# Two opening blocks of 256 rows, and a planner with thresholds of its own for each block

## The chip, the cores and the metric

The kernel runs on one core of one Trainium2 chip. The time is device microseconds of one execution, the median of three runs. The profile is that of one further execution.

## The reference

A recommendation tower for a batch of 2048 rows, all in float32. 32 embedding tables give 32 vectors of 64 values to each row. For each of the 496 pairs of fields a matrix of its own, 64 by 64, stands between the two vectors, and the 496 numbers per row go, with 16 dense values, through three layers.

```
e = stack([tbl_f[ids[:, f]] for f in range(32)], axis=1)     # 2048 x 32 x 64
i, j = triu_indices(32, k=1)                                 # 496 pairs
z = sum(einsum('bpd,pde->bpe', e[:, i], W) * e[:, j], -1)    # 2048 x 496
h = concatenate([z, dense_ctx], axis=1)                      # 2048 x 512
h = relu(h @ W_top1 + b_top1)                                # 512
h = relu(h @ W_top2 + b_top2)                                # 256
y = h @ W_top3                                               # 2048 x 1
```

## The kernel before

The batch is cut into five blocks of 128, 384, 512, 512 and 512 rows (`WIDE`, L23; `SUBS` counts their units of 128 rows). Two fields at a time form a "pair" of 128 columns, so there are 16 pairs, numbered 0 to 15.

**Gathering.** GpSimd gathers rows of the tables, 128 rows of one table per instruction (L646): 2 instructions a pair for each unit of 128 rows, 512 in all, in the order of blocks and pairs. Pairs 0 to 3 of a block go to one of two `kept` buffers, the others to a ring of four slots (`raw`, `RAWS` = 4): a slot is filled again once the pair in it has been turned.

**Turns.** TensorE transposes a landed pair into the bank `side` (L708), and ScalarE (ACT) copies it to `x` (L897). `x` has one place per pair, so a pair of the next block is turned only when the present block has used its place for the last time.

**Products.** A *near* step multiplies one pair, transposed, by the weights of up to four field pairs (L731, L732; L722 to L728 for the pairs of fields inside a pair, called own) and has as many columns as the block has rows. VectorE multiplies the result in PSUM by the other pair's values (L999), into `prods`. The own steps read shuffled copies of `x` (`mixed`), which SyncE makes by DMA. There are 76 nears in a block and 44 in the last. A *cross* step takes 128 rows of a pair n of 4 or more as the stationary operand and 512 columns of weights for the four kept pairs (L745, L746), 12 for each 128 rows of the batch; VectorE multiplies by the kept rows (L1008), and the 16 sums over 64 values are shared: 12 by ACT (L911), 4 by VectorE (L1040). The last block has 32 *mirror* steps too (L758, L1023), which GpSimd adds up (L658).

**Sums and layers.** Four nears are summed over partitions at a time by a burst of 16 matmuls (L776). The three layers of a block are seven or thirteen *pieces* (L810, L814, L821), which are made in the middle of the next block; the last block's stand at the end. Weights come in 16 chunks over SyncE's queue, chunk n of 4 and up after the turn of pair n - 4.

**The order.** Nothing decides at run time: `schedule()` writes the order of each engine's work when the kernel is built. It walks through the steps of a block (nears, crosses, mirrors) and keeps running times `pe`, `dve`, `act`, `pool` by costs written into it. `behind = dve - pe` (L299) is how much work VectorE has in hand. Ahead of every step a loop asks whether a job is put in: a burst of sums, a piece of the layers or a turn. `late` (L303) counts how many nears over five wait to be summed and is -9 in block 0; `slow` (L305) is by how many pieces the block lags behind an even spread of them, and -9 in block 0 too. `LAG` is the time that the planner lets pass between the end of TensorE's work and the start of VectorE's or ACT's. The planner's left ring has three slots (`RING`), so TensorE can be at most three steps ahead of VectorE.

Of the kernel before, what the change touches and what calls it, by code (L numbers as in the profile page):

```python
# [19 lines left out]
H1, H2 = 512, 256  # L20


WIDE = [128, 384, 512, 512, 512]  # L23
BLOCKS = len(WIDE)
FROM = [sum(WIDE[:t]) for t in range(BLOCKS)]
SUBS = [n // P for n in WIDE]

# [18 lines left out]
NEAR, GROUP, late = [], [], []  # L46
for n in range(1, PAIRS):
    more = [(m, n) for m in (range(n) if n < KEPT else range(KEPT, min(n, HELD)))]
    if n == HELD - 1:
        more, late = more[:3], more[3:]  # L50
# [45 lines left out]
PSLOTS = 7  # L96
# [1 line left out]
AHEAD = 3  # L98
CSLOTS = 4

LAG = 0.25
RAWS = 4

MSLOTS = 4
# [33 lines left out]

PARTS = [2 if WIDE[t] == BANK and t < BLOCKS - 1 else 1 for t in range(BLOCKS)]
PIECES = [[(o, h) for o in range(MLPS) for h in range(1 if o == MLPS - 1 else PARTS[t])] for t in range(BLOCKS)]  # L140
# [11 lines left out]
def schedule():  # L152
# [6 lines left out]
    pool, pe, dve, act, side, kind = 4.0, 0.0, 0.0, 0.0, 0.0, None  # L159
# [4 lines left out]
    def change(to):  # L164
        nonlocal pe, kind
        if kind != to:
            pe += {"x": 0.16, "z": 0.12}.get(to, 0.2)
        kind = to
# [13 lines left out]
    def take(wide):  # L182

        nonlocal act, side
        act = max(act, pe + LAG) + 0.2 + wide / 1200
        side = act + 0.1

    def turn(where):
# [5 lines left out]
        pe += 0.112 * SUBS[g // PAIRS]  # L194
        take(WIDE[g // PAIRS])
        turned.append(pe)
# [22 lines left out]
    def sums(where):  # L219
# [10 lines left out]
        change("z")  # L230
        pe += 1.706 * WIDE[t] / BANK
        bursts += 1
# [4 lines left out]
    for t in range(BLOCKS):  # L237
        here = []
        order.append(here)
        near, far, mirror, todo = 0, 0, 0, list(PIECES[t - 1]) if t else []  # L240
        crossed = t == 0
        last, last_near = {}, {}

        for j, p in enumerate(NEAR_OF[t]):
# [12 lines left out]
        def may_turn():  # L257
            g = len(turned)
            if g >= BLOCKS * PAIRS or g // PAIRS > t + 1 or pe < landed[g] + AHEAD:
                return False  # L260
            n = g % PAIRS
            return g // PAIRS == t or near > last_near[n] and len(here) > last.get(n, 0) + 3 \
                and (n < KEPT or far >= (n - KEPT + 1) * SUBS[t])

        for i in range(STEPS[t]):
# [3 lines left out]
            can_near = p is not None and ready > GROUP[p]  # L269
# [13 lines left out]
            while not (can_near or can_far or can_mirror) or not can_near and near < NEARS[t] \  # L283
# [6 lines left out]
                can_near = near < NEARS[t] and ready > GROUP[NEAR_OF[t][near]]  # L290
                can_far = far < CROSSES[t] and ready > KEPT + far // SUBS[t]
            if t == LAST and i == STEPS[t] - 2:
                jobs.setdefault(where, []).append(("second", 0))
                change("x")
                pe = max(pe, folded[-1], side) + 0.45
                take(WIDE[t])

            while True:
                behind = dve - pe  # L299
                pending = NSTART[t] + near - BURST * bursts  # L300
                may_sum = pending >= BURST and near_done[BURST * bursts + 3] < pe + 0.3

                late = pending - 5 if may_sum and t else -9  # L303
                made = len(PIECES[t - 1]) - len(todo)
                slow = (i + 4) * (len(PIECES[t - 1]) + 0.5) / STEPS[t] - made if todo and crossed and side <= pe else -9  # L305
                if pending >= PSLOTS and can_near or late >= 0 and behind > 2.2 - 0.5 * late and late >= slow:
                    if may_turn() and side <= pe:
                        turn(where)
                    sums(where)
                elif not crossed and bursts >= NSTART[t] // BURST and side <= pe \  # L310
                        and len(act_done) >= CSTART[t] and act_done[CSTART[t] - 1] < pe:

                    sum_dve(where, sum(c[0] == t for c in for_dve), 0)
                    jobs.setdefault(where, []).append(("fourth", t - 1))
                    change("x")
                    pe += 0.112 * SUBS[t - 1]
                    take(WIDE[t - 1])
                    crossed = True
                elif slow > 0 and behind > 2.2 - 0.7 * slow or slow > 2:
                    make(where)  # L320
                elif may_turn() and side <= pe and behind > 1.8:
                    turn(where)
                else:
                    break
# [3 lines left out]
            if u >= RING and left_done[u - RING] + 0.1 > pe:  # L328
                pe = left_done[u - RING] + 0.2

            start, k = max(dve, pe + 0.86 + LAG), CSTART[t] + far
            choice = [(near_by - near, "near")] if can_near else []
# [5 lines left out]
            if what == "near":  # L338
                m, n = NEAR[p]
                here.append(near)  # L340
                for k in range(4 * n, 4 * n + 4) if m is None else (m, n):
                    last[k] = i
                near += 1
                pe = max(pe, ready_x[t * PAIRS + (n if m is not None else 4 * n + 3)]) \
                    + max(0.858 * WIDE[t] / BANK, 0.43)
                sum_dve(where, CSLOTS, pe + LAG)
                dve = max(dve, pe + LAG) + (2 * WIDE[t] + 66) / 960
                near_done.append(dve)
            elif what == "mirror":
                here.append(NEARS[t] + CROSSES[t] + mirror)  # L350
                pe += 0.858
                sum_dve(where, CSLOTS, pe + LAG)
                if mirror >= MSLOTS:
                    dve = max(dve, folded[(mirror - MSLOTS) // 2] + 0.1)
                dve = max(dve, pe + LAG) + 1.137
                if mirror % 2:
# [21 lines left out]


ORDER, JOBS, ACT_SUMS, DVE_SUMS, SUMMED_AHEAD = schedule()  # L380

NEAR_DONE = [[START[t] + ORDER[t].index(j) + 1 for j in range(NEARS[t])] for t in range(BLOCKS)]
# [751 lines left out]
```

## Time and profile before

| | |
|---|---|
| median of three runs | 800.62 us (800.62 to 801.89) |
| the profiled execution, its own time | 801.06 us |
| its span, from the first to the last instruction | 799.3 us |
| busy: TensorE, VectorE, ACT, GpSimd | 760.0, 651.5, 605.3, 573.1 us |

The span is what the trace covers; the time of the execution is a little longer. Matmuls overlap, and their recorded ends include the way through the array, so a TensorE that is busy all the time can still have room. GpSimd's gathers count as busy while they are issued; the rows land later.

### The profile page before, as it was taken

The numbers are of one execution on the slowest core, as the hardware profiler recorded it, in microseconds if no ns is written. First come the engines' busy times: TensorE is split into PE (matmuls) and PEld (weight loads), VectorE is DVE, ScalarE is ACT, GpSimd is POOL, SyncE is SP. The second block draws the span as 40 slices with busy tenths as digits, with TensorE's granted clock in tenths as the row PEclk, the third lists the DMA queues.
The fourth block names the chain that finished last, engine by engine and source line by source line (L and its number), as shares of the span: only waits on it lengthen the run. The fifth ranks groups of instructions, "written<-read, shape, count | busy, mean of one in ns | idle before, by whom it ended". The sixth has DMA issues, their size and how long they took to land. (4 is left out here: it accounts for less than half of the span.)

```text
span 799.3 us, 16168 instructions
## 1 busy us (share of the span) xinstructions
PE 760.0 (95%) x4468; PEld 324.2 (41%) x4468; DVE 651.5 (82%) x769; ACT 605.3 (76%) x4620; POOL 573.1 (72%) x628
## 2 busy tenths in 40 slices
PE   2788899999999999999999999999999999999998
PEld 1455444444433333333334444443434433334333
DVE  1477788989986788899898888888887999999960
ACT  1456387898867786888899888889885787978942
POOL 6777777777777777777777777777777728778830
PEclk9999999999999999999999999999999999999999
DMA  4771221111122121111222121111123100100010
GB/s 133 210 255 28 54 47 28 47 28 28 48 54 54 28 53 28 28 28 28 56 54 54 27 55 27 27 28 27 27 55 80 28 11 1 27 2 1 2 29 1
DMA packets 27435, 36.45 MB, mean 46 GB/s; under 512 B 10608, under 2 KB 13856, under 8 KB 27344
## 3 DMA queue, kind: packets, MB, share of 16 engines
q0 software_dynamic: 16384, 16.81, 10.0%
q1 hardware_dynamic: 10672, 18.50, 7.9%
q8 instruction: 36, 0.59, 0.3%
q14 instruction: 55, 0.45, 0.2%
q10 hardware_dynamic: 288, 0.10, 0.0%
HBM read 26.97 MB, written 0.01 MB: 34 GB/s over the span
## 5 line engine op out<-in xcount | busy, mean ns | idle before, releaser
L911 ACT ACTIVATE cprods<-cprods 128x64 f32<-128x64 f32 x2236 | 535.3, 244 | 12.5 <-DVE cprods L1008 12.1
L911 ACT ACTIVATION_READ_ACCUMULATOR cprods<-cprods 128x1 f32 x2236 | 424.4, 190 | 0.0
L646 POOL DMA_INDIRECT raw<-in_tbl,idx x352 | 332.9, 946 | 108.3 <-issue 105.5
L999 DVE TENSOR_TENSOR prods<-left,x 128x1024 f32<-128x1024 f32 (+2 forms) x328 | 313.7, 983 | 62.9 <-PE left L732 50.6
L731 PE MATMUL left<-x,w 64*128 64x512 f32 (+2 forms) x656 | 274.7, 524 | 7.7 <-DVE cprods L1008 6.4
L1008 DVE TENSOR_TENSOR cprods<-left,kept 128x1024 f32<-128x1024 f32 x192 | 233.6, 1220 | 50.8 <-PE left L746 45.5
L732 PE MATMUL left<-x,w 64*128 64x512 f32 (+2 forms) x656 | 275.0, 524 | 0.0
L745 PE MATMUL left<-w,x 64*128 64x512 f32 x384 | 205.1, 619 | 2.7 <-DVE cprods L1008 1.4
L746 PE MATMUL left<-w,x 64*128 64x512 f32 x384 | 205.4, 620 | 0.0
L646 POOL DMA_INDIRECT kept<-in_tbl,idx x160 | 151.5, 947 | 51.8 <-issue 48.5
L731 PEld LDWEIGHTS left<-x,w 64*128 64x128 f32 x656 | 110.1, 191 | 139.3 <-issue 77.9
L776 PE MATMUL z_sum<-prods,sel 128*32 128x512 f32 (+2 forms) x1392 | 135.8, 509 | 0.0
L732 PEld LDWEIGHTS left<-x,w 64*128 64x128 f32 x656 | 110.1, 191 | 0.0
L745 PEld LDWEIGHTS left<-w,x 64*128 64x128 f32 x384 | 64.3, 188 | 96.5 <-issue 57.0
L897 ACT COPY x<-side 128x512 f32<-128x512 f32 (+2 forms) x80 | 39.5, 494 | 69.5 <-PE side L708 69.1
L1040 DVE TENSOR_REDUCE cz<-cprods 128x4 f32<-128x256 f32 (+1 forms) x196 | 78.0, 427 | 0.4
L776 PEld LDWEIGHTS z_sum<-prods,sel 128*32 128x32 f32 x1392 | 36.0, 110 | 71.7 <-issue 44.0
L746 PEld LDWEIGHTS left<-w,x 64*128 64x128 f32 x384 | 64.3, 188 | 0.0
L658 POOL TENSOR_TENSOR raw<-raw 128x1024 f32<-128x1024 f32 (+4 forms) x40 | 41.1, 1027 | 22.5 <-DVE raw L1023 20.0
L658 POOL TENSOR_TENSOR x<-x 128x1024 f32<-128x1024 f32 (+4 forms) x40 | 41.1, 1028 | 10.0 <-DVE x L1023 7.5
L810 PE MATMUL side<-z,w 128*128 128x256 f32 (+2 forms) x192 | 47.9, 392 | 0.0
L810 PEld LDWEIGHTS side<-z,w 128*128 128x128 f32 x192 | 32.6, 190 | 23.6 <-issue 16.5
(47 smaller groups left out, 398.9 us busy)
## 6 DMA issues: line engine op xcount, KB each, us to landing
mixed<-x SPq DMA_DIRECT2D x48, 128.0 KB
raw<-in_tbl,idx POOLq DMA_INDIRECT x352
w<-in_w_pairs SPq DMA_DIRECT2D x5, 768.0 KB, 5.6
kept<-in_tbl,idx POOLq DMA_INDIRECT x160, 2.4
mixed<-x SPq DMA_DIRECT2D x16, 96.0 KB
w<-in_w_pairs SPq DMA_DIRECT2D x2, 640.0 KB, 4.0
w<-in_w_top SPq DMA_DIRECT2D x1, 1024.0 KB
w<-in_w_pairs SPq DMA_DIRECT2D x2, 448.0 KB, 3.2
```

The costliest lines, as they stand in the source:

```text
L646: pool.indirect_dma_start(rows, None, tables[2 * n + h], bass.IndirectOffsetOnAxis(ap=idx[:, i:i + 1], axis=0),).then_inc(landed, 16)
L658: nc.gpsimd.tensor_tensor(v[:, :, 0:n], v[:, :, 0:n], v[:, :, n:2 * n], ALU.add).then_inc(folded, 1)
L731: nc.tensor.matmul(left_bank(u, 0, wide), w[low, c:c + P], x_pair(t, m, low), start=True, stop=True)
L732: nc.tensor.matmul(left_bank(u, 1, wide), w[high, c:c + P], x_pair(t, m, high), start=True, stop=True).then_inc(left_ready, 1)
L745: nc.tensor.matmul(left_bank(u, 0, BANK), x[low, cols], w[low, c:c + KEPT_COLS], start=True, stop=True)
L746: nc.tensor.matmul(left_bank(u, 1, BANK), x[high, cols], w[high, c:c + KEPT_COLS], start=True, stop=True).then_inc(left_ready, 1)
L776: last = nc.tensor.matmul(z_sum[32 * g:32 * g + 32, 0:WIDE[t]], sel[:, 30 - 2 * s:62 - 2 * s], moving, start=(s == 0 and c < 2), stop=(r + ...
L810: return nc.tensor.matmul(bank, w1[:, c * H1 + j * P:c * H1 + (j + 1) * P], part(t, h, z_chunk(t, c)), start=(c == Z_ORDER[0]), stop=(c == ...
L911: last = nc.scalar.activation(one, one, ACT.Copy, accum_out=cz[:, c:c + 1])
L999: nc.vector.tensor_tensor(prods_both(q, wide), left_both(u, wide), by, ALU.mult).then_inc(prods_ready, 1)
L1008: nc.vector.tensor_tensor(cprods_segs(q, 0, SEGS).rearrange("p (a n) -> p a n", a=2), left_both(u, BANK), by.rearrange("p (a n) -> p a n", ...
L1040: last = nc.vector.tensor_reduce(cz[:, cols[e]:cols[e] + more], cprods_segs(CSTART[t] + k, e, e + more).rearrange("p (a n) -> p a n", n=D) ...
```

## The change

Blocks 0 and 1 have 256 rows each instead of 128 and 384. `LAG` is 0.15 instead of 0.25. The constants by which the planner puts in sums, pieces and turns come from a row per block of the table `PACE`; before, all blocks had (2.2, 0.5, 2.2, 0.7, 1.8, 0.0) in its terms. The number of sums, turns and steps in all is the same, and a piece of either block has 256 columns.

```diff
@@ -20,7 +20,7 @@
 H1, H2 = 512, 256
 
 
-WIDE = [128, 384, 512, 512, 512]
+WIDE = [256, 256, 512, 512, 512]
 BLOCKS = len(WIDE)
 FROM = [sum(WIDE[:t]) for t in range(BLOCKS)]
 SUBS = [n // P for n in WIDE]
@@ -98,7 +98,16 @@
 AHEAD = 3
 CSLOTS = 4
 
-LAG = 0.25
+LAG = 0.15
+
+
+PACE = [
+    (2.0, 0.3, 2.4, 0.7, 1.4, -0.6),
+    (2.2, 0.6, 2.4, 0.7, 1.6, -0.6),
+    (2.6, 0.7, 2.2, 0.5, 2.0, -0.6),
+    (2.0, 0.4, 2.8, 0.6, 2.0, 0.2),
+    (2.0, 0.2, 2.0, 0.4, 1.6, 0.0),
+]
 RAWS = 4
 
 MSLOTS = 4
@@ -239,6 +248,7 @@
         order.append(here)
         near, far, mirror, todo = 0, 0, 0, list(PIECES[t - 1]) if t else []
         crossed = t == 0
+        sums_at, sums_by, top_at, top_by, turn_at, first = PACE[t]
         last, last_near = {}, {}
 
         for j, p in enumerate(NEAR_OF[t]):
@@ -303,7 +313,7 @@
                 late = pending - 5 if may_sum and t else -9
                 made = len(PIECES[t - 1]) - len(todo)
                 slow = (i + 4) * (len(PIECES[t - 1]) + 0.5) / STEPS[t] - made if todo and crossed and side <= pe else -9
-                if pending >= PSLOTS and can_near or late >= 0 and behind > 2.2 - 0.5 * late and late >= slow:
+                if pending >= PSLOTS and can_near or late >= 0 and behind > sums_at - sums_by * late and late >= slow + first:
                     if may_turn() and side <= pe:
                         turn(where)
                     sums(where)
@@ -316,9 +326,9 @@
                     pe += 0.112 * SUBS[t - 1]
                     take(WIDE[t - 1])
                     crossed = True
-                elif slow > 0 and behind > 2.2 - 0.7 * slow or slow > 2:
+                elif slow > 0 and behind > top_at - top_by * slow or slow > 2:
                     make(where)
-                elif may_turn() and side <= pe and behind > 1.8:
+                elif may_turn() and side <= pe and behind > turn_at:
                     turn(where)
                 else:
                     break
```

## Rows read from the trace of the kernel before

**Rows 1.** The page: busy time, share of the span and instructions by engine.

```profile
...
PE 760.0 (95%) x4468; PEld 324.2 (41%) x4468; DVE 651.5 (82%) x769; ACT 605.3 (76%) x4620; POOL 573.1 (72%) x628
...
```

**Rows 2.** Busy time by stretch: TensorE, weight loads, VectorE, ACT, GpSimd; clock; DMA.

```profile
...
0.00:51.00 51.00, 31.63 (x295) 19.39 (x295) 20.72 (x44) 17.05 (x119) 35.33 (x41) 0.97 0.68 207
51.00:86.00 35.00, 30.03 (x397) 20.14 (x396) 26.00 (x57) 24.55 (x189) 26.48 (x28) 1.00 0.24 64
86.00:100.00 14.00, 12.11 (x87) 5.28 (x89) 10.49 (x12) 2.81 (x14) 10.50 (x12) 0.97 0.22 56
100.00:226.00 126.00, 124.19 (x805) 54.94 (x801) 111.21 (x137) 107.15 (x837) 95.45 (x101) 0.99 0.16 37
226.00:330.00 104.00, 100.04 (x517) 38.55 (x519) 83.85 (x90) 76.78 (x571) 78.50 (x83) 1.00 0.19 43
415.00:603.00 188.00, 188.00 (x1018) 78.10 (x1016) 161.89 (x178) 162.88 (x1248) 142.15 (x151) 1.00 0.17 39
650.00:776.00 126.00, 122.23 (x582) 46.75 (x579) 119.25 (x132) 102.88 (x830) 88.45 (x112) 1.00 0.04 10
...
```

**Rows 3.** GpSimd's timeline: start, duration, line, operation; first and last gather.

```profile
...
3.79 1.09 POOL L646 DMA_INDIRECT kept<-in_tbl,idx  x1 [3.33 <-DMA idx<-in_ids]
...
643.99 0.94 POOL L646 DMA_INDIRECT kept<-in_tbl,idx  x1 [0.30 <-issue]
...
```

**Rows 4.** Instructions by line and shape, count, busy time and mean ns; idle time before.

```profile
...
L911 ACT ACTIVATE cprods<-cprods 128x64 f32<-128x64 f32 x2236 | 535.3, 244 | 12.5 <-DVE cprods L1008 12.1 <-issue 0.3
...
L1008 DVE TENSOR_TENSOR cprods<-left,kept 128x1024 f32<-128x1024 f32 x192 | 233.6, 1220 | 50.8 <-PE left L746 45.5 <-ACT cprods L911 2.8 <-issue 0.3
...
L745 PE MATMUL left<-w,x 64*128 64x512 f32 x384 | 205.1, 619 | 2.7 <-DVE cprods L1008 1.4 <-DVE prods L999 0.5
...
L731 PE MATMUL left<-x,w 64*128 64x512 f32 x368 | 187.9, 608 | 1.2 <-DVE cprods L1008 1.2
...
L1040 DVE TENSOR_REDUCE cz<-cprods 128x4 f32<-128x256 f32 x183 | 69.4, 410 | 0.4
L999 DVE TENSOR_TENSOR prods<-left,x 128x768 f32<-128x768 f32 x72 | 66.0, 950 | 7.1 <-PE left L732 5.9 <-PE z_sum L776 0.9
...
L731 PE MATMUL left<-x,w 64*128 64x384 f32 x144 | 57.4, 510 | 0.3
...
L810 PE MATMUL side<-z,w 128*128 128x256 f32 x128 | 31.9, 392 | 0.0
...
L731 PE MATMUL left<-x,w 64*128 64x128 f32 x144 | 29.4, 322 | 6.2 <-DVE cprods L1008 5.2 <-DVE prods L999 0.7
L776 PE MATMUL z_sum<-prods,sel 128*32 128x384 f32 x304 | 28.5, 492 | 0.0
...
L999 DVE TENSOR_TENSOR prods<-left,x 128x256 f32<-128x256 f32 x72 | 27.7, 419 | 27.3 <-PE left L732 24.4 <-ACT x L897 2.8
...
L776 PE MATMUL z_sum<-prods,sel 128*32 128x128 f32 x304 | 13.1, 294 | 0.0
...
L810 PE MATMUL side<-z,w 128*128 128x384 f32 x32 | 11.4, 499 | 0.0
...
L810 PE MATMUL side<-z,w 128*128 128x128 f32 x32 | 4.6, 288 | 0.0
...
```

**Rows 5.** TensorE's timeline: start, duration, line, operation; idle time before in brackets.

```profile
...
26.39 1.06 PE L745 MATMUL left<-w,x 64*128 64x512 f32 x1
...
98.65 0.55 PE L708 MATMUL side<-ident,raw 128*128 128x128 f32 x3 [1.89 <-DMA raw<-in_tbl,idx]
...
99.93 0.84 PE L731 MATMUL left<-x,w 64*128 64x384 f32 x1
...
236.26 0.66 PE L708 MATMUL side<-ident,raw 128*128 128x128 f32 x4 [0.34 <-DMA raw<-in_tbl,idx]
...
266.18 0.66 PE L708 MATMUL side<-ident,raw 128*128 128x128 f32 x4 [1.78 <-DMA raw<-in_tbl,idx]
...
316.26 0.66 PE L708 MATMUL side<-ident,raw 128*128 128x128 f32 x4 [0.60 <-DMA raw<-in_tbl,idx]
...
```

## The prediction, made before the changed kernel was run

> **What bounds the kernel now.** I read the page first: TensorE is busy 760.0 us of a span of 799.3, VectorE 651.5 [rows 1]. That average hides stages, so next came busy time by stretches, cut where the blocks of the batch end: block 0 at 86 us, block 1 at 226, block 2 at about 415, block 3 at 603 (the last product of each width, or of each block's closing run, in VectorE's timeline) [rows 2]. The reader is to see four regimes. Up to 100 us TensorE has done 73.8 us of work and VectorE 57.2. From 100 to 226 TensorE is busy 98.6%, VectorE 88%. From 226 to 330 TensorE loses 4.0 us and from 415 to 603 nothing. From 650 to 776 both are nearly full, 122.2 and 119.3 of 126. So the start is where idle time lies, and afterwards TensorE sets the pace, with VectorE beside it at the end.
>
> The third view was GpSimd's timeline [rows 3]. The first gather starts at 3.79, the last of 512 at 643.99: (643.99 - 3.79) / 511 = 1.253 us each, without a gap to speak of. The gather is therefore a clock of its own: a pair of fields of a 128-row block needs 2 gathers (2.5 us), of 256 rows 4 (5.0), of 384 rows 6 (7.5), and rows can be used some 2 us after that. Last, the costs of each shape [rows 4] and TensorE's passes around waits [rows 5].
>
> **The change, part one: widths.** Nothing is added or removed in rows of the batch. Nears stay 76 in both blocks, only at widths 256 and 256 instead of 128 and 384; crosses go from 12 and 36 to 24 and 24; gathers and transposes from 32 and 96 to 64 and 64 128-row units. I cost each at both settings.
>
> VectorE, near products: 72 of each width take 27.7 and 66.0 us, 0.385 and 0.917 each [rows 4]. There is no row at 256 columns; the time lies between these two, and since it grows with the columns I take the middle, 0.651, by which the sum over both blocks stays what it was. TensorE, near products: per near 29.4/72 = 0.408, 57.4/72 = 0.797 and 187.9/184 = 1.021; the middle gives 0.603, the line 0.573. The 4 us between them are mostly passes of block 0 at the lower clock (below), so I take 0.573. Layers: 32 instructions at 128 and 384 columns take 4.6 + 11.4 = 16.0 us, and at 256 columns 31.9/128 = 0.249 each, so 64 take 15.9 [rows 4]: no saving, but block 0's own pieces are twice as long and fall into block 1, block 1's are shorter and fall into block 2. So the work is conserved, and the widths can gain or lose only by idle time at the start.
>
> How much can be done by when? After the change pair n lands at about 3.8 + 5.0(n + 1) + 2 us: pair 7 at 46, pair 15 at 86. Pairs 0 to 7 unlock 12 nears, 1 own step and 8 crosses. TensorE: 12 x 0.573 + 0.57 + 8 x 205.1/192 (1.068) + 8 transposes of a pair at half of 0.66 + 2 bursts of sums at about 1.1 = 6.9 + 0.6 + 8.5 + 2.6 + 2.2 = 20.8 us (a burst is 16 instructions, 0.69 at 128 and 1.50 at 384 columns). VectorE: 13 x 0.651 + 8 x (233.6/192 + 69.4/183) = 8.5 + 12.8 = 21.3 us [rows 4, 5]. From pair 8 on each arrival brings more work than its 5 us (4 nears and 2 crosses are 2.6 + 3.2 = 5.8 us of VectorE, and it grows by a near per pair), so from about 51 us the engines need not starve again in block 0. At the end of block 0, near 122 us by these rates, seven pairs of block 1 have landed; before, two or three had.
>
> Ledger of TensorE's lost time up to 226 us. Before: idle 19.4 + 5.0 + 1.9 + 1.8 = 28.1 [rows 2], plus passes at the lower clock, 72 x (0.408 - 0.349) = 4.2 for the nears of block 0 (0.349 is the line's value at 128 columns), and an estimated 3 for the crosses and the stretch after 98.65 [rows 4, 5]: 35. After: 51 - 20.8 = 30.2 until saturation, then 175 us at the 1.4% idle of the stretch from 100 to 226, 2.5: 32.7. Gain 2.4 us. The same ledger for VectorE: before, 168.4 us done by 226; after, 21.3 by 51 and the remaining 147.1 at 88.3% take 167, so 218: gain 8. TensorE is the fuller engine in that stretch, so I take a value near its own ledger: **3 us**, bounds -3.4 (the clock rival below) and +8.
>
> TensorE's clock. A wait of 1.89 us for gathered rows ends at 98.65, and behind it passes of 384 columns take 0.84 us where the mean of the shape is 0.510; that is its lower level (1.2 GHz) of two, a factor 1.65 in the recorded duration. At 26.39 a cross pass still takes 1.06 against a mean of 0.619 [rows 4, 5]. By these rows the lower level of the start is hidden behind the arrivals as long as the work of pairs 4 to 7 fits between them, and the 3 us stand. The Trainium skill (TensorE: Matmul & The Clock Gate, Part 1: The HAM clock gate) says that the slow clock is the default state and that activity lifts it. The trace agrees in that the slow passes stand at the start and behind a wait; by that rule a start with fewer instructions per microsecond keeps the slow clock for longer, and the term would be about -3 in place of +3.
>
> Other cover. ACT: 8 crosses with 12 segments at 535.3/2236 = 0.24 us each are 2.9 x 8 = 23 us against some 20 us between the landings of pairs 4 and 8 [rows 4], so ACT may hold one or two crosses back; the nears cover it. SyncE: weight chunk n waits for the turn of pair n - 4, and block 0's pairs now come every 5.0 us, so chunks are asked for at half the rate and remain ahead; the shuffled copies behind them in that queue wait for pairs that are there. GpSimd: four raw slots hold 20 us of 5.0 us pairs in place of 30 of 7.5 in block 1. Its pair 8 is gathered from 124 us and needs pair 4 turned, which landed near 111 and needs only block 0's group 15 nears behind it. If that turn came at 130, all later gathers would slip 6 us; blocks 2 to 4 run 60 us and more behind their gathers at their ends, so most of that would still be covered. I cost it at 0.
>
> **Part two: thresholds and LAG.** These move jobs among steps; the number of sums, pieces and turns stays, and in block 0 only the turn threshold (1.8 to 1.4) can act, since late and slow are -9 there. No row prices an order. What shows: TensorE idles 4.0 us from 226 to 330, of which 1.78 in one wait for gathered rows, and VectorE 6.8 us from 650 to 776 [rows 2, 5]. The bound above is a gain of 4 in block 2 and, with half of VectorE's, of 7. The bound below: in block 3 the sums' demand on VectorE's lead changes from 2.2 to 2.0 us; were each of its 19 bursts to starve VectorE by that 0.2, 3.8 us. Smaller LAG makes the planner see VectorE 0.1 us less behind, which the thresholds partly undo. I take **1 us** of gain, bounds -4 and +7.
>
> **Sum.** The profiled execution took 801.06 us, 1.76 around a span of 799.3, and lies 0.44 above the median of 800.62. 801.06 - 3 - 1 = 797.06; on the median's scale 796.6.
>
> **Rivals.**
> No difference that lasts: the start gains 3 us, but block 2 opens with few pairs landed, and its waits for gathered rows [rows 5] grow by as much, since gathers keep their time. For it: TensorE stands waiting at the landing in 4 of the turns from 236.26 to 316.26. Against: crosses are there as filler, and block 2 begins at about the same time. Time 800.
>
> Slower, by the clock: pairs 4 to 7 at the lower level. They bring 7 x 0.573 + 8 x 1.068 + 4 x 0.33 + 2.2 = 16.0 us of TensorE, at 1.65 times 26.4, against the 20 us between the landings of pairs 4 and 8: 6.4 over. That turns +4 into -2.4: 803.5. It decides if the lower level lasts beyond pair 6's landing at 41 us. For it: few instructions before 31 us. Against: from pair 4 on TensorE has work for most of each interval, and before the change the level rose soon after 26.39 in such a stretch. The same page of the Trainium skill, Part 1, would have it last.
>
> The order is worth more: the thresholds recover the idle time of block 2 and half of VectorE's at the end, 4 + 3 on top of 3: 790.6.
>
> Slower, by the order: bursts set in where VectorE's lead is too short, 4 us lost and 3 gained at the start, 801.6, or 803.5 where the start gives but 1. GpSimd stalled in block 1 would add to this one.
>
> **How the numbers follow.** Forecast (792 to 799) 0.50; order worth more 0.11; no difference 0.18; slower by the clock 0.13; slower by the order 0.08. The median tells 0.2%, 1.6 us, from no change. Faster 0.61, same 0.18, slower 0.21. The range, 788 to 804, leaves out some 5% below and 9% above; the forecast's own is 792 to 799.
>
> **What would show it.** VectorE's busy time up to 51 us near 21 as before, with TensorE at 21 to 28 rather than 31.6; no wait for gathered rows from 51 to 120; block 0 ends at 118 to 128 and block 1 at 222 to 230; gathers end at 644 still; VectorE from 650 to the end as full as now. Near passes of 256 columns with a spacing of 0.21 us from about 36 us on speak for the forecast, twice that beyond 46 for the clock rival. A last gather past 648 would mean that the raw ring stalled. I am wrong if the order of blocks 2 to 4 moves more than 5 us either way, which no row here bounds well.

## Result and profile after

The changed kernel takes 790.3 us (median of 3 runs, 789.59 to 790.71) against 800.62, a ratio of 0.9865 [0.9842, 0.9887]. Its profiled execution has a span of 788.5 us, 10.8 less than before. The gain is real and larger than forecast: 10.3 us by the medians where 4 was written. The page's row of busy time, for the kernel after:

```profile
...
PE 751.6 (95%) x4468; PEld 330.1 (42%) x4468; DVE 651.0 (83%) x769; ACT 605.0 (77%) x4620; POOL 571.6 (73%) x628
...
```

Beside [rows 1] the instructions are as many, and VectorE is busy for 651.0 us in place of 651.5; TensorE's recorded busy time falls from 760.0 to 751.6 us. The same stretches as in [rows 2], for the kernel after (TensorE, weight loads, VectorE, ACT, GpSimd; clock; DMA share; GB/s):

```profile
...
0.00:51.00 51.00, 23.55 (x122) 10.61 (x122) 14.66 (x19) 10.93 (x67) 36.12 (x42) 1.00 0.42 111
51.00:86.00 35.00, 33.49 (x288) 17.29 (x284) 30.37 (x49) 29.02 (x234) 26.46 (x29) 1.00 0.68 213
86.00:100.00 14.00, 13.25 (x114) 7.09 (x114) 12.64 (x20) 11.72 (x91) 10.43 (x12) 1.00 0.13 27
100.00:226.00 126.00, 124.28 (x1036) 70.07 (x1032) 109.16 (x161) 103.00 (x789) 95.31 (x101) 1.00 0.16 38
226.00:330.00 104.00, 103.88 (x580) 41.70 (x578) 91.68 (x100) 80.09 (x612) 78.53 (x84) 1.00 0.19 43
415.00:603.00 188.00, 188.00 (x1022) 77.90 (x1020) 160.44 (x174) 156.10 (x1188) 142.24 (x151) 1.00 0.18 39
...
```

Up to 51 us TensorE does 8.1 us less than before and VectorE 6.1 less; from 51 to 100 they make up 4.6 and 6.5. From 226 to 330 TensorE's 4.0 us of idle time are gone and VectorE does 7.8 us more. Which block gains shows in VectorE's timeline. A block ends with its last product; in the kernel after that is the product of its last own step (`prods<-left,mixed`) in each block. For the kernel after:

```profile
...
129.70 0.68 DVE L1009 TENSOR_TENSOR prods<-left,mixed 128x512 f32<-128x512 f32 x1
...
227.87 0.69 DVE L1009 TENSOR_TENSOR prods<-left,mixed 128x512 f32<-128x512 f32 x1
...
402.25 1.22 DVE L1009 TENSOR_TENSOR prods<-left,mixed 128x1024 f32<-128x1024 f32 x1
...
589.41 1.22 DVE L1009 TENSOR_TENSOR prods<-left,mixed 128x1024 f32<-128x1024 f32 x1
...
761.56 1.23 DVE L1009 TENSOR_TENSOR prods<-left,mixed 128x1024 f32<-128x1024 f32 x1 [1.49 <-issue]
...
```

Start plus duration gives the ends 130.4, 228.6, 403.5, 590.6 and 762.8. In some other kernels a cross is the last product of a block, as in block 2 of the kernel before, which ends at 412.9; there the cross counts. By this measure block 3 of the kernel before ends at 598.8, and the cuts at 415 and 603 us in [rows 2] lie behind the ends of the blocks. The table has the same for every kernel below: the end of block 1, how long blocks 1 to 4 took from the end of the block before them, the span of the profiled execution, the median and its ratio to the kernel before on the same chip, in 3 or 5 rounds. (Blocks 0 and 1 together are 512 rows in all of them, so the end of block 1 compares across widths, its duration does not.)

| kernel | end b1 | b1 | b2 | b3 | b4 | span | median | ratio [95%] |
|---|---|---|---|---|---|---|---|---|
| before | 225.9 | 139.4 | 187.1 | 185.9 | 174.7 | 799.3 | 800.62 | 1 |
| **after** | 228.6 | 98.2 | 174.9 | 187.1 | 172.2 | 788.5 | 790.3 | 0.9865 [0.9842, 0.9887] |
| e1 widths | 232.5 | 101.9 | 175.2 | 187.4 | 176.0 | 797.4 | 799.7 | 0.9986 [0.9976, 0.9995] |
| e2 thresholds | 226.0 | 141.6 | 188.4 | 184.9 | 173.0 | 797.9 | 800.27 | 0.9995 [0.9986, 1.0004] |
| e3 widths, LAG | 234.5 | 103.9 | 176.0 | 187.0 | 172.2 | 796.0 | 798.03 | 0.9967 [0.9955, 0.9979] |
| e4 no row 1 | 235.0 | 103.9 | 175.8 | 186.7 | 172.1 | 795.3 | 796.38 | 0.9946 [0.9932, 0.9959] |
| e5 row 1 only | 228.7 | 98.2 | 175.9 | 187.6 | 174.7 | 792.6 | 794.38 | 0.9918 [0.9905, 0.9932] |
| e6 old LAG | 228.2 | 98.2 | 176.3 | 186.9 | 176.8 | 793.9 | 795.81 | 0.9937 [0.9925, 0.9949] |
| e7 split pieces | 226.2 | 141.2 | 187.6 | 187.1 | 174.5 | 801.0 | 802.47 | 1.0017 [1.0008, 1.0025] |
| e8 later rows | 224.8 | 140.0 | 186.8 | 185.9 | 174.7 | 797.9 | 800.75 | 1.0 [0.999, 1.001] |
| e9 sums slope | 232.0 | 100.9 | 175.6 | 187.0 | 172.2 | 793.1 | 794.93 | 0.9928 [0.9915, 0.9942] |
| e10 busy start | 228.6 | 98.2 | 174.9 | 187.1 | 172.2 | 788.5 | 790.3 | 0.9873 [0.9858, 0.9888] |
| e11 no row 4 | 228.2 | 98.1 | 174.9 | 187.2 | 173.6 | 789.6 | 791.53 | 0.9889 [0.9873, 0.9904] |
| e12 planned best | 230.2 | 100.4 | 174.5 | 188.8 | 171.9 | 798.5 | 799.73 | 0.9988 [0.9979, 0.9997] |
| e13 late pieces | 225.8 | 139.1 | 186.8 | 185.9 | 172.5 | 796.7 | 798.46 | 0.9976 [0.9965, 0.9987] |
| e14 LAG, late pieces | 229.0 | 98.2 | 176.3 | 186.9 | 174.5 | 792.4 | 793.32 | 0.9909 [0.9893, 0.9925] |
| e15 cross first | 229.0 | 98.2 | 174.9 | 187.2 | 172.1 | 788.9 | 790.69 | 0.9872 [0.9853, 0.9891] |
| e16 short layers | 225.9 | 138.8 | 185.9 | 185.9 | 174.8 | 798.1 | 799.18 | 0.998 [0.997, 0.9991] |

So the 10.8 us of span are: block 1 ends 2.7 later, block 2 is 12.2 shorter, block 3 is 1.2 longer, block 4 is 2.5 shorter, and the rest after it is the same 25.7. A span is one execution. The executions of the kernel before, over all comparisons, took 799.4 to 802.5 us, so a difference of one or two us between two spans is weaker evidence than one between medians.

### The profile page after: what moved, and what is told of

Its sections match the earlier page's. It is cut to its first block and busy times, and to the rows that moved or that the text cites. A ratio compares the mean times of both kernels' runs of the same rounds, so it can differ in the third digit from the quotient of the medians.

```text
span 788.5 us, 16168 instructions
## 1 busy us (share of the span) xinstructions
PE 751.6 (95%) x4468; PEld 330.1 (42%) x4468; DVE 651.0 (83%) x769; ACT 605.0 (77%) x4620; POOL 571.6 (73%) x628
## 5 line engine op out<-in xcount | busy, mean ns | idle before, releaser
L1009 DVE TENSOR_TENSOR prods<-left,x 128x1024 f32<-128x1024 f32 (+1 forms) x328 | 314.3, 983 | 65.1 <-PE left L742 51.1
L741 PE MATMUL left<-x,w 64*128 64x512 f32 (+1 forms) x656 | 277.2, 523 | 3.7 <-DVE cprods L1018 3.7
L742 PE MATMUL left<-x,w 64*128 64x512 f32 (+1 forms) x656 | 277.3, 524 | 0.0
L755 PE MATMUL left<-w,x 64*128 64x512 f32 x384 | 199.6, 606 | 1.3 <-DVE cprods L1018 0.5
L756 PE MATMUL left<-w,x 64*128 64x512 f32 x384 | 200.1, 607 | 0.0
L741 PEld LDWEIGHTS left<-x,w 64*128 64x128 f32 x656 | 111.8, 188 | 136.8 <-issue 81.8
L786 PE MATMUL z_sum<-prods,sel 128*32 128x512 f32 (+1 forms) x1392 | 135.8, 508 | 0.0
L742 PEld LDWEIGHTS left<-x,w 64*128 64x128 f32 x656 | 111.8, 188 | 0.0
L755 PEld LDWEIGHTS left<-w,x 64*128 64x128 f32 x384 | 65.1, 186 | 88.6 <-issue 53.1
L907 ACT COPY x<-side 128x512 f32<-128x512 f32 (+1 forms) x80 | 39.4, 492 | 62.4 <-PE side L718 61.8
L786 PEld LDWEIGHTS z_sum<-prods,sel 128*32 128x32 f32 x1392 | 36.5, 109 | 68.8 <-issue 39.0
L756 PEld LDWEIGHTS left<-w,x 64*128 64x128 f32 x384 | 65.1, 186 | 0.0
L820 PE MATMUL side<-z,w 128*128 128x256 f32 x192 | 47.9, 392 | 0.0
L820 PEld LDWEIGHTS side<-z,w 128*128 128x128 f32 x192 | 34.5, 189 | 20.3 <-issue 16.5
```

The lines of the kernel that those rows point to most:

```text
L741: nc.tensor.matmul(left_bank(u, 0, wide), w[low, c:c + P], x_pair(t, m, low), start=True, stop=True)
L742: nc.tensor.matmul(left_bank(u, 1, wide), w[high, c:c + P], x_pair(t, m, high), start=True, stop=True).then_inc(left_ready, 1)
L755: nc.tensor.matmul(left_bank(u, 0, BANK), x[low, cols], w[low, c:c + KEPT_COLS], start=True, stop=True)
L756: nc.tensor.matmul(left_bank(u, 1, BANK), x[high, cols], w[high, c:c + KEPT_COLS], start=True, stop=True).then_inc(left_ready, 1)
L786: last = nc.tensor.matmul(z_sum[32 * g:32 * g + 32, 0:WIDE[t]], sel[:, 30 - 2 * s:62 - 2 * s], moving, start=(s == 0 and c < 2), stop=(r + ...
L820: return nc.tensor.matmul(bank, w1[:, c * H1 + j * P:c * H1 + (j + 1) * P], part(t, h, z_chunk(t, c)), start=(c == Z_ORDER[0]), stop=(c == ...
```

## Experiments

### The two halves of the change alone

e1 is the kernel before with the new widths, e2 the kernel after with the old ones.

```diff
e1: -WIDE = [128, 384, 512, 512, 512]      e2: -WIDE = [256, 256, 512, 512, 512]
    +WIDE = [256, 256, 512, 512, 512]          +WIDE = [128, 384, 512, 512, 512]
```

> Blocks of 256 and 256, with LAG 0.25 and the old thresholds in all blocks. Theory A (the widths make the gain, by the start and by a block 2 that no longer waits): the time falls by 7 to 10 us, and block 2 takes some 175 us of VectorE's timeline instead of 187. Theory B (the thresholds and LAG make the gain, the widths only the 2.4 us of the ledger up to block 1's end): 797.5 to 799, and block 2 takes 182, that is 187 less the 5 us of layers that moved to block 1. Theory C (the chip follows the planner's own running times): a fall of 6 us, to 794.5.

> Blocks of 128 and 384 as before, with LAG 0.15 and the new thresholds. Theory A: within 2 us of before, and block 2 still waits some 4 us for gathered rows. Theory B: 7 to 8 us less than before, 793, and no such waits. Theory C: 2.6 us less, 798.

Measured 799.7 and 800.27, where the kernel before took 800.74 beside them: the halves bring 1.0 and 0.5 us alone, and together they bring 10.3. Neither expectation that gives the gain to one half stands: e1 has block 2 at 175.2 us, as its theory A said, but not the time that was to follow, and e2 stays within 2 us of before, as its theory A said. The table shows why the gain can't be halved: e1 shortens block 2 by 11.9 of the 12.2 us that the change gains there, but block 1 ends 6.6 later, and blocks 3 and 4 and the rest pay 3.4 more. From e1 to the kernel after, thresholds and `LAG` take 8.9 us off the span: 3.9 by the end of block 1, 0.3 each in blocks 2 and 3, 3.8 in block 4, 0.6 behind it.

### The steps between

Relative to the kernel after: e3 has all rows of `PACE` old (so widths and `LAG`), e4 only block 1's row old, e5 only block 1's row new, e6 the old `LAG`. e9 is e3 with one number changed, the slope by which waiting sums lower their threshold in block 1.

```diff
e3: PACE: all five rows (2.2, 0.5, 2.2, 0.7, 1.8, 0.0)
e4: PACE[1]: -(2.2, 0.6, 2.4, 0.7, 1.6, -0.6)   +(2.2, 0.5, 2.2, 0.7, 1.8, 0.0)
e5: PACE[0], [2], [3], [4] -> (2.2, 0.5, 2.2, 0.7, 1.8, 0.0)
e6: -LAG = 0.15   +LAG = 0.25
e9: e3 with PACE[1] = (2.2, 0.6, 2.2, 0.7, 1.8, 0.0)
```

> Blocks of 256 and 256 and LAG 0.15, old thresholds in all blocks. Theory A: as with the widths alone, within 1.5 us. Theory B (thresholds carry it): 797 to 799. Theory C: 9.4 us less than before, 791.

> The changed kernel with the old thresholds in block 1 alone. Theory A: as the changed kernel, 790 to 792. Theory B: a good part of the gain goes, 793 to 797. Theory C: 4 us over the changed kernel, 794.5, and block 1 ends 4 to 5 us later.

> Blocks of 256 and 256, LAG 0.15, new thresholds in block 1 alone, the old ones in the other four. Theory A (the row of block 1 carries the whole of the thresholds' part): 790 to 792, as the changed kernel, with block 1 at 98 us. Theory B (the rows work together): 794 or more. Theory C (the planner's own running times): 3.4 us above the changed kernel, 793.7.

> The changed kernel with LAG 0.25. Theory A (LAG gains 3.8 us in the last block and costs 2 us in block 1, which the row of block 1 takes back): 793 to 795, with the last block at 175 to 176 us instead of 172. Theory B (LAG's effect in the last block was an accident of one order): within 1.5 us of the changed kernel. Theory C: 6.3 us above, 796.6.

> Blocks of 256 and 256, LAG 0.15, old thresholds everywhere but for one number: 0.6 for 0.5 in block 1's threshold for sums. In the plan the 22 distances between places with a burst or a piece in block 1 are then 2 to 6 steps (with the old thresholds 1 to 6, three of them 1; with the whole new row 3 to 5). Theory A (TensorE and VectorE stall where long jobs stand close together, so even spacing is the gain): block 1 takes 100 to 102 us, between 103.9 with the old row and 98.2 with the new one, and the time is 795 to 797.5. Theory B (the gain of the row lies elsewhere, in the earlier turns): block 1 at 103.9 and 798.

By medians the change is a chain of four steps: widths 1.0 (800.74 to 799.7), `LAG` 1.7 (to 798.03), block 1's row 3.7 (to 794.38), the other rows 4.1 (to 790.3). Against what was expected: e3 lies 1.7 us below e1, just outside theory A and inside B; e4 and e5 came out as B; e6 fell between A and C; e9 has block 1 as A said, with the time 0.07 us below A's range. Undone alone from the full kernel, block 1's row costs 6.1 us and `LAG` 5.5 (medians), more than they bring in the chain: the steps lean on each other.

Block 1's row acts in its own block: 103.9 us without it (e3, e4), 98.2 with it (e5, e6, after), and 100.9 with the slope alone (e9). What it does is seen in TensorE's timeline; first e3 (start, duration; L820 is a piece, L786 a burst; two L741 make a near, two L755 a cross):

```profile
...
178.69 1.99 PE L820 MATMUL side<-z,w 128*128 128x256 f32 x8
180.62 0.48 PE L741 MATMUL left<-x,w 64*128 64x256 f32 x1
...
181.25 1.07 PE L786 MATMUL z_sum<-prods,sel 128*32 128x256 f32 x16
182.25 0.69 PE L755 MATMUL left<-w,x 64*128 64x512 f32 x1
...
184.81 0.48 PE L741 MATMUL left<-x,w 64*128 64x256 f32 x1 [0.56 <-DVE cprods L1018]
...
```

and the same place in the kernel after:

```profile
...
177.01 1.07 PE L786 MATMUL z_sum<-prods,sel 128*32 128x256 f32 x16
...
180.37 1.99 PE L820 MATMUL side<-z,w 128*128 128x256 f32 x8
...
184.80 1.07 PE L786 MATMUL z_sum<-prods,sel 128*32 128x256 f32 x16
...
188.60 1.07 PE L786 MATMUL z_sum<-prods,sel 128*32 128x256 f32 x16
...
```

With the old row a piece and a burst stand 2.6 us apart with one near between them; VectorE runs dry, a cross and two nears follow at once, and TensorE then stands 0.56 us, since VectorE has not freed a place of the ring. With the new row such jobs stand 3.4, 4.4 and 3.8 us apart, and TensorE waits nowhere. Over block 1 it adds up; busy time by stretch (columns as above), e3:

```profile
...
130.59:234.53 103.94, 100.57 (x820) 55.73 (x818) 84.33 (x124) 79.26 (x602) 77.85 (x83) 1.00 0.20 38
...
```

and the kernel after:

```profile
...
130.38:228.57 98.19, 98.19 (x820) 56.41 (x818) 84.93 (x124) 79.28 (x603) 74.22 (x79) 1.00 0.17 39
...
```

Of the 5.8 us, 3.4 are idle time of TensorE that has gone, and 2.4 are shorter busy time of the same 820 instructions. VectorE's crosses from 128 to 236 us (busy, mean ns, idle time before and what ended it) in e3:

```profile
...
L1018 DVE TENSOR_TENSOR cprods<-left,kept 128x1024 f32<-128x1024 f32 x25 | 30.6, 1224 | 12.8 <-PE left L756 12.0
...
```

and in the kernel after:

```profile
...
L1018 DVE TENSOR_TENSOR cprods<-left,kept 128x1024 f32<-128x1024 f32 x25 | 30.6, 1225 | 4.7 <-PE left L756 4.3
...
```

VectorE idles 20.0 us before all its work from 128 to 236 us in e3 and 14.3 in the kernel after; the crosses have the fall, the nears do not. e9 brings 3.0 of the 5.8 us by the slope alone, which spaces bursts and pieces more evenly; which constants of the row bring the rest was not taken apart.

e4 shows one thing more, GpSimd's queue of waits from 140 to 165 us (waited for: us in total, times, longest):

```profile
...
POOL raw L656 <- PE side L718: 6.3, 1, 6.3
...
```

That is the raw ring full, as the prediction had named it. Blocks 2 and 3 take 175.8 and 186.7 us in e4 and 176.0 and 187.0 in e3: the 6.3 us cost nothing later, though the last gather starts at 648.45 us, 4.5 later than in the kernel before.

`LAG` acts in block 4: 176.8 us (e6) and 172.2 (after); with the old rows 176.0 (e1) and 172.2 (e3). With the old rows it also makes block 1 2.0 us longer (101.9 to 103.9), and with the new ones block 2 1.4 shorter (176.3 to 174.9).

### The start

Up to 41 us the kernel after keeps TensorE busy for 14.1 us only (23.55 less the 9.46 from 41 to 51), and at its lower clock. In e10 it gets 53 matmuls more, ahead of the turns 1 to 5, whose results later work overwrites; in e15 a cross of pair 4 may come before the seventh near.

```diff
e10 (TensorE's turn):
+for _ in range({1: 9, 2: 10, 3: 9, 4: 5, 5: 20}.get(g, 0)):
+    nc.tensor.matmul(z_sum[:, 0:P], ident[:, :], ident[:, :], start=True, stop=True)
e15:
-and (near < 7 or pe > landed[len(turned)] + 1):
+and (near < 6 or pe > landed[len(turned)] + 1):
```

> The changed kernel with 53 extra matmuls of 128 by 128 on a constant in TensorE's idle time ahead of the turns of pairs 1 to 5 (results overwritten by the first sums), so that TensorE is busy from 11 us on and its clock rises before the work comes. Theory A (the lower clock up to 41 us is hidden behind the arrival of rows): 789.5 to 791, block 0's end within 1 us. Theory B (the lower clock costs time in the start): block 0 ends 3 us earlier or more, and the time is 785 to 787.5.

> The changed kernel with 6 in place of 7 nears as the count up to which the planner turns the next pair at once: the two crosses of pair 4 are then put ahead of the turn of pair 5, where TensorE stood waiting 5.6 us at 36 us. Theory A (up to 46 us the arrival of rows sets the pace and idle time there costs nothing): block 0's end within 1 us of 130.4, 789.5 to 791. Theory B (TensorE's idle time in the start is time lost): block 0 ends 2 to 3 us earlier, 787 to 788.5.

The kernel after, TensorE's timeline:

```profile
...
27.93 0.63 PE L741 MATMUL left<-x,w 64*128 64x256 f32 x1
...
36.35 0.69 PE L718 MATMUL side<-ident,raw 128*128 128x128 f32 x2 [5.64 <-DMA raw<-in_tbl,idx]
...
41.62 0.59 PE L755 MATMUL left<-w,x 64*128 64x512 f32 x1
...
45.41 0.38 PE L741 MATMUL left<-x,w 64*128 64x256 f32 x1
...
```

and e10:

```profile
...
16.21 0.38 PE L744 MATMUL left<-x,w 64*128 64x256 f32 x1
...
26.92 0.38 PE L744 MATMUL left<-x,w 64*128 64x256 f32 x1
...
```

The added matmuls lift the clock from its lower level (0.63 for a pass of 256 columns) to the upper (0.38) 25 us earlier, and TensorE is busy for 34.11 us up to 51. The time is 790.3 us as without them, with every block's end the same to 0.1 us. e15 fills most of the wait of 5.64 us at 36.35 and has done 9.1 us of VectorE's work by 40 us where the kernel after has 5.3; it takes 790.69. Where the lead goes shows at the turn near 79 us, whose weight load (PEld) waits for rows. In the kernel after:

```profile
...
78.73 0.20 PEld L718 LDWEIGHTS side<-ident,raw 128*128 128x128 f32 x2 [0.49 <-DMA raw<-in_tbl,idx]
...
```

in e10:

```profile
...
78.82 0.20 PEld L720 LDWEIGHTS side<-ident,raw 128*128 128x128 f32 x2 [1.35 <-DMA raw<-in_tbl,idx]
...
```

and in e15:

```profile
...
79.27 0.20 PEld L718 LDWEIGHTS side<-ident,raw 128*128 128x128 f32 x2 [2.38 <-DMA raw<-in_tbl,idx]
...
```

All three start this turn within 0.6 us of each other, and the kernel that was further ahead has waited longer. So neither the idle time that e15 fills nor the lower clock costs anything here: a lead won earlier is lost in waits for rows by 79 us, and behind that the order sets the pace.

### Block 2

Block 2 gains 11.9 us by the widths alone (e1). Two theories: the pieces of block 1's layers, made in block 2, starve VectorE when they have 384 columns; or the rows still arriving pace block 2's first 90 us, and the widths only let more work be fitted in. e7 splits the pieces into halves of 192 columns, e8 makes the planner expect the rows 3 us later, and e16 leaves out 128 of the 384 columns in the first two layers of block 1, all three in the kernel before.

```diff
e7:  -PARTS = [2 if WIDE[t] == BANK and t < BLOCKS - 1 else 1 for t in range(BLOCKS)]
     +PARTS = [2 if 0 < t < BLOCKS - 1 else 1 for t in range(BLOCKS)]
e8:  -pool, pe, dve, act, side, kind = 4.0, ...     +... = 7.0, ...
e16: -bank = side[:, 0:WIDE[t] // PARTS[t]]         (and both layers' operands)
     +bank = side[:, 0:256 if t == 1 else WIDE[t] // PARTS[t]]
```

> The kernel before with the layers of the 384-row block made in halves of 192 columns instead of at one go, all else as before. Theory A (pieces of 384 columns hold TensorE for 2.8 us, longer than VectorE's work in hand, and VectorE idles 6.8 us behind the six of them): the idle time behind pieces falls under 3 us and block 2 from 187 us to 182 to 185. Theory B (TensorE binds block 2 and VectorE's idle time costs nothing): block 2 gets no shorter, or 1 to 3 us longer, since 192 columns cost TensorE more than half of 384.

> The kernel before with the planner told that the gather starts 3 us later than it does (7.0 for 4.0), all else as before; turns are then put behind the moment of landing. Theory A (TensorE runs 1 to 2 us ahead of the plan in block 2 and waits for rows, 3.8 us in block 2): those waits go, and the time falls by 2 to 4 us, less what the start loses. Theory B (the waits only move idle time about): block 2 stays at 187 us, and the time is 800 to 803.

> The kernel before with the first two layers of the 384-row block made for its first 256 columns only (the other 128 of that block's results are left out), all else and the order as before: 12 matmul groups fewer columns, 17.1 us of TensorE become 12.0 in block 2. Theory A (TensorE binds block 2, and of its 12.2 us of gain 5.1 are layers that the widths moved to block 1): block 2 at 182 us, 795 to 796. Theory B (the 5.1 us turn into longer waits for gathered rows, which keep their time): block 2 at 186 to 187, waits of 7 us and more, 800.

VectorE's waits from 226 to 413 us (waited for: us in total, times, longest), before:

```profile
...
DVE cprods L1008 <- PE left L746: 13.3, 12, 2.1
DVE prods L999 <- PE left L732: 10.2, 11, 1.7
...
```

and e7:

```profile
...
DVE prods L999 <- PE left L732: 14.1, 12, 4.3
DVE cprods L1008 <- PE left L746: 8.5, 15, 1.4
...
```

23.5 us and 22.6: shorter pieces only move VectorE's waits, block 2 takes 187.6 for 187.1, and the kernel gets slower by 0.17%, as theory B said. e8 leaves TensorE's waits for rows from 226 to 330 where they were, 3.6 us in 4 for 3.8 in 4, and does not move the time, also as its theory B said. In e16 TensorE has 5.1 us less to do in the layers (48 instructions by 11.4/32 - 31.9/128 = 0.107 us, [rows 4]; measured, 17.1 us become 12.0), yet block 2 gets only 1.2 us shorter, and this wait grows; TensorE's waits from 226 to 330 us, before:

```profile
...
PE side L708 <- DMA raw<-in_tbl,idx: 3.8, 4, 1.8
...
```

and e16:

```profile
...
PE side L708 <- DMA raw<-in_tbl,idx: 4.8, 4, 2.0
PE side L708 <- ACT h L940: 0.5, 1, 0.5
...
```

Of the 5.1 us, 1.2 shorten the block, 2.1 come back as idle time of TensorE (4.0 to 6.1 us over the whole block), and the rest is in longer recorded times of other instructions (the bursts' 38.1 us become 39.3). The time is 799.18 us, 0.9980 of before. Theory B is near for the block, but the waits grew less than it said (4.8 us, not 7): only a part of the time taken off TensorE goes back to the rows.

What the widths do to block 2 can be added up between the ends of blocks 1 and 2. TensorE is busy 183.1 of 187.1 us before and 174.8 of 175.2 in e1: 3.6 us of idle time have gone, the waits for rows. The 8.3 us of busy time are 5.1 of layers (17.1 and 12.0), 2.3 of bursts (20 and 19) and 0.7 of turns (19 and 18), made in other blocks now, and 0.2 of the rest. So most of the 11.9 us are work that moves, and only 3.6 are idle time recovered.

The other part of the account is when block 2 begins. Products of block 2 that VectorE has done by 316 us: 55 to 57 with the old widths, where block 1 ends at 224.8 to 226.2. With the new widths the count follows the end of block 1: 59 to 61 where that is 228.2 to 230.2, 57 at 232.0 (e9), 56 at 232.5 (e1), 54 and 55 at 234.5 and 235.0 (e3, e4). The full change has 61, 5 more than e1, and its block 1 ends 3.9 us earlier: what the row of block 1 gains there lasts.

### The last block

From 650 us to the end VectorE is nearly full (119.25 of 126 us in [rows 2]), so what counts is what VectorE has done before. Pieces of block 3's layers in the first steps of block 4 take TensorE's time from that. Counting the pieces that the planner puts ahead of one of the first eleven steps: none in e2, e3, e4, e9, e10, e12, e15 and after, where block 4 takes 171.9 to 173.0 us; one in e5, e6 and e11, 173.6 to 176.8; two in the kernel before, e1, e7, e8 and e16, 174.5 to 176.0. So a piece there goes with a longer block, though two do not cost more than one. e11 has the last block's row old; e13 forbids pieces in the first 12 steps of block 4 in the kernel before, e14 in the kernel after with the old `LAG`.

```diff
e11: PACE[4]: -(2.0, 0.2, 2.0, 0.4, 1.6, 0.0)   +(2.2, 0.5, 2.2, 0.7, 1.8, 0.0)
e13: -elif slow > 0 and behind > 2.2 - 0.7 * slow or slow > 2:
     +elif (t < LAST or i >= 12) and (slow > 0 and behind > 2.2 - 0.7 * slow or slow > 2):
e14: LAG = 0.25, and the same condition (t < LAST or i >= 12) ahead of the thresholds
```

> The changed kernel with the old thresholds in the last block. Theory A (with block 3 ending at 591 the row of the last block is worth 2.5 us, the difference between the run with block 1's row alone and the changed kernel): the last block takes 174 to 175 us and the time is 792.5 to 793.5. Theory B (those 2.5 us come from the rows of blocks 2 and 3): 790 to 791. Theory C (the planner's own running times): 1 us above the changed kernel.

> The kernel before with one rule added to the planner: no piece of the layers in the first 12 steps of the last block (before, two stand there); widths, LAG and thresholds as before. Theory A (the last block begins with VectorE short of work and ends with VectorE full, so a piece at its beginning costs VectorE time that can't be made up): the last block falls from 174.7 to 172 to 173 us, the time to 798 to 799. Theory B (LAG works on the last block in some other way): 174.5 to 175, and 800.5.

> The changed kernel with LAG 0.25 and the same rule for the last block's first 12 steps (with LAG 0.25 alone the last block took 176.8 us and had one piece in the first 10 steps). Theory A: the last block at 172 to 173.5 us, 791 to 792.5. Theory B: 176 to 177 us, 795 to 796.

Busy time from 590 to 650 us (columns as above), before:

```profile
...
590.00:650.00 60.00, 60.00 (x316) 25.60 (x314) 53.52 (x56) 42.03 (x309) 41.60 (x44) 1.00 0.18 43
...
```

and e13:

```profile
...
590.00:650.00 60.00, 60.00 (x324) 24.73 (x322) 55.16 (x58) 45.40 (x342) 40.78 (x44) 1.00 0.20 43
...
```

With the same start of block 4 (598.9 and 598.5 us), VectorE does 1.6 us and ACT 3.4 us more before 650, the block gets 2.2 us shorter, and the kernel is 0.9976 [0.9965, 0.9987] of before. That part is shown, as theory A said. e14 gets back 2.3 of the 4.6 us that `LAG` is worth in block 4, between its two theories; with no piece in the first steps block 4 still takes 174.5 us, and the other half is open. e11 makes block 4 1.4 us longer and takes 791.53, 1.2 more than the kernel after and less than its theory A said.

### The planner's own time

If the gain were what the planner computes, a search for the lowest planned end should find more. e12 has the rows that such a search gave: planned end 749.0 us, where the plan of the kernel after ends at 756.6 and that of before at 769.7.

```diff
e12: PACE = [(3.1, 2.4, 0.7, -1.9, 0.6, -0.2), (1.1, -3.7, 2.6, 1.1, 8.4, -5.3), (2.5, 0.5, 2.2, 1.3, 2.0, -3.5),
             (1.2, 1.9, 2.4, 2.3, 2.2, 1.5), (2.5, 0.5, 2.4, 0.0, 2.2, -3.8)]
```

> Widths and LAG of the changed kernel, thresholds found by a random search for the shortest time in the planner's own running times: blocks 2, 3 and 4 end 4, 5 and 7.6 us earlier there than in the changed kernel. Theory C (the chip follows the planner's running times): 782 to 785. Theory B (the running times are good to a few us only, and a search finds their errors): 787 to 794.

It takes 799.73 us, slower than either theory said. Its block 4 ends at 765.4, 2.6 us later than in the kernel after, where the plan had it 7.6 earlier, and 33.1 us follow instead of 25.7. TensorE's timeline behind the last steps, for e12:

```profile
...
775.50 1.09 PE L796 MATMUL side<-ident,cz 128*128 128x128 f32 x4 [5.72 <-issue]
776.51 3.64 PE L786 MATMUL z_sum<-prods,sel 128*32 128x512 f32 x16
...
```

and for the kernel after:

```profile
...
768.51 1.92 PE L786 MATMUL z_sum<-prods,sel 128*32 128x512 f32 x16
...
```

The last steps of e12 are crosses: from 765.4 to 775.5 ACT is still busy with their sums (10.0 of 10.1 us), TensorE stands 5.72 us, and the burst behind that takes 3.64 us for 1.92. The planned end is TensorE's and does not count ACT's sums. The planner has the right sign for the change (13.1 planned, 10.3 measured), but its number is no forecast.

## Why the prediction was right in direction and wrong in size

**Where the time is lost.** Right that TensorE sets the pace after 100 us. Wrong in what follows from the idle start: I valued the change by a ledger of TensorE's lost time up to 226 us, 35 against 32.7. e10 and e15 show that the part of this time that they take away had no price, since the waits for rows up to 79 us take it back, and the ledger's end, block 1 done earlier, did not come either (228.6 against 225.9, of which 5.1 us are layers that fall into block 1 now). So the reason given for the gain failed, and that its sign was right is luck.

**The costs of the widths** held for the layers and for VectorE's nears and missed for TensorE's nears. The costs of each shape, for the kernel after (busy time, mean ns | idle time before):

```profile
...
L741 PE MATMUL left<-x,w 64*128 64x256 f32 x288 | 87.7, 412 | 3.7 <-DVE cprods L1018 3.7
L820 PE MATMUL side<-z,w 128*128 128x256 f32 x192 | 47.9, 392 | 0.0
...
```

A layer's instruction is 47.9/192 = 0.249 us as taken from [rows 4]. VectorE's near is 93.8/144 = 0.651, as taken. TensorE's is 87.7/144 = 0.609, close to the middle (0.603) that I turned down for 0.573. Measured alone, the widths are worth 1.0 us by the median; the term was 3. It hides 11.9 us by which block 2 gets shorter against 6.6 by which block 1 ends later, and I had neither.

**The start's numbers.** VectorE has done 14.66 us by 51 us where 21 was forecast: the planner put off pair 4's crosses to 41 us. TensorE's 23.55 lies within 21 to 28. Block 0 ends at 130.4 (118 to 128 forecast), block 1 at 228.6 (222 to 230). Of waits for rows from 51 to 120 us there is one, the weight load's 0.49 at 78.73; none was forecast. The gathers end at about 643:

```profile
...
641.94 0.95 POOL L656 DMA_INDIRECT kept<-in_tbl,idx  x1 [0.30 <-issue]
...
```

**The clock.** The passes take 0.63 us up to 40 us and their upper-clock durations from 41 on; "from about 36" was forecast, and beyond 46 was the rival's condition. The Trainium skill (TensorE: Matmul & The Clock Gate, Part 1: The HAM clock gate) has activity lift the slow default, and the traces agree: with the matmuls that e10 adds the passes take 0.38 us at 16.21, without them 0.63 up to 40. In the kernel before the level rises near 27 us (a cross takes 1.06 us at 26.39 [rows 5] and 0.70 at 27.24), so the lower level does last longer after the change, as the rival had it. That it costs the kernel time is what e10 refutes for this start.

**Thresholds and `LAG`** is the step that failed: "I take **1 us** of gain, bounds -4 and +7". With the old widths it is 0.5 us (e2, within the noise), with the new ones 9.4 (799.7 to 790.3), above the upper bound. Two errors. I bounded it by idle time in the trace of the kernel before, 4.0 us of TensorE in block 2 and half of VectorE's in the last block, and left out block 1, where the new widths bring idle time of their own as long as the thresholds are the old ones: 3.9 of the 8.9 us of span come by the end of block 1, 0.3 in block 2. TensorE's idle time is only part of such a cost (3.4 of 5.8 us between e3 and the kernel after); VectorE's waits behind a piece and a burst that stand too close show it more fully (12.0 against 4.3 us before crosses), as does work that VectorE has not done before the stretch in which it is full (2.2 us, e13). And I added the two parts of the change as if they were independent: the widths are worth 1.0 us under the old thresholds and 10.0 under the new ones (800.27 to 790.3).

**The rivals.** "The order is worth more", given 0.11, forecast 790.6, and the time is 790.3. Its mechanism holds in part: block 2's idle 4.0 us did go, but e1 shows it gone by the widths (no wait for rows in it from 226 to 330); half of VectorE's idle time at the end is not the source either, since it is still there, 4.8 of 112 us up to the end of block 4 and 4.4 in the kernel before up to the same point (2.4 of the 6.8 us that the prediction read lie behind it). That its time is met is luck. Busy time, kernel after:

```profile
...
650.00:762.00 112.00, 110.17 (x535) 43.01 (x532) 107.23 (x116) 91.45 (x732) 88.08 (x112) 1.00 0.05 11
...
```

"No difference that lasts" had the rows of block 2 wait longer; they wait no more at all. "Slower, by the clock" came close to its condition, since the lower level lasted to 41 us, and it cost nothing; its 803.5 is counted from the profiled execution and would be 803.0 on the median's scale. The stall of GpSimd, costed at 0, happened in e4 for 6.3 us and cost nothing, as taken.

## What to carry to other kernels

Where two engines alternate over a short ring, price a change of order by the spacing of the long jobs on the one engine and by the waits that they cause on the other, and not by the idle time of the fuller engine alone. Two parts that steer the same plan are to be run apart and together before either is given a share. When one block gets shorter, look first for work that has only moved to another. Idle time while rows still arrive was worth nothing here, as the next wait for rows took back what had been gained.

## What the runs showed of the hardware

The granted clock of a stretch and the length of a pass do not go together here. For the kernel after:

```profile
...
10.00:26.00 16.00, 6.18 (x22) 3.21 (x24) 2.07 (x3) 1.37 (x4) 12.14 (x13) 1.00 0.40 107
26.00:41.00 15.00, 7.91 (x44) 3.49 (x42) 2.77 (x4) 0.86 (x3) 11.34 (x13) 1.00 0.55 153
...
```

and for e10:

```profile
...
10.00:26.00 16.00, 12.04 (x78) 10.29 (x80) 1.98 (x3) 1.28 (x4) 12.04 (x14) 1.00 0.42 106
26.00:41.00 15.00, 12.61 (x100) 10.06 (x100) 3.27 (x5) 0.95 (x3) 11.34 (x13) 0.89 0.56 152
...
```

The column reads 1.00 from 26 to 41 us where the kernel after's passes of 256 columns take 0.63, and 0.89 in e10 in that same stretch, where they take 0.38 at 26.92. In these stretches, which of the two levels (1.2 or 2.4 GHz) TensorE runs at can be read from the durations of one shape, and not from this column.
